# The byte loads of the expanding stages, issued by ScalarE instead of SyncE

### What does this kernel compute?

```python
def _L1_gnn_ref(X, edge_index, edge_weight):
    dst, src = (edge_index[0], edge_index[1])
    messages = edge_weight[:, None] * X[src]
    return jax.ops.segment_sum(messages, dst, num_segments=X.shape[0])
...
# layer 2: two graph convolutions, each
    h = x @ W
    msg = h[src] * norm[:, None]
    agg = jax.ops.segment_sum(msg, dst, num_segments=n_nodes)
    return agg + b
...
# layer 3
    msgs = feat[src_idx] * affine[:, None]
    agg = jax.ops.segment_sum(msgs, dst_idx, num_segments=feat.shape[0])
```

### What was edited?

ScalarE now issues the byte loads. It issues the first three of a pass ahead of its loop, and then one behind the first of each four emptyings. SyncE issues only the stores. The buffers, the slots, the bytes and the conditions of the loads stay the same. Two waits that SyncE did once ahead of the passes (for the byte and the metadata stores of the stage before) are now done by ScalarE as well.

```diff
-            def load_src(p, b, k):
-                sp.wait_ge(e_hot, b * 4 + (listed(p) + 4))
-                sp.nop(nofuse=True)
-                sp.dma_start(OHB[k], src_dram[ds(b * (4 * GROUP_ROWS), 4 * GROUP_ROWS)].partition_broadcast(P)).then_inc(s_row[k], 16)
-
...
             def expand_io(p):
-                for b in range(3):
-                    load_src(p, b, b)
-                with sp.Fori(0, SROUNDS - 1) as i:
-                    for b in range(4):
-                        load_src(p, i * 4 + (b + 3), (b + 3) % 4)
-                        for r in range(4 * b, 4 * b + 4):
-                            store_units(p, i, r)
-                for b in range(4):
-                    if b == 0:
-                        load_src(p, SROUNDS * 4 - 1, 3)
-                    for r in range(4 * b, 4 * b + 4):
-                        store_units(p, SROUNDS - 1, r)
+                with sp.Fori(0, SROUNDS) as i:
+                    for r in range(FR):
+                        store_units(p, i, r)
...
+            def load_src(p, b, k):
+                act.wait_ge(e_hot, b * 4 + (listed(p) + 4))
+                act.dma_start(OHB[k], src_dram[ds(b * (4 * GROUP_ROWS), 4 * GROUP_ROWS)].partition_broadcast(P)).then_inc(s_row[k], 16)
+
             def unit_pass(p):
 
                 act.wait_ge(x_ready, p)
-                with act.Fori(0, SROUNDS) as i:
+                act.wait_ge(s_src, 16 * (SGROUPS // 4 + 1))
+                act.wait_ge(s_norow, 16)
+
+                def empty(i, r):
+                    act.wait_ge(e_mm, i * FR + (listed(p) + r + 5))
+                    act.wait_ge(s_ur[r % 4], i * 64 + 16 * (SGROUPS // 4 * (p - 2) + r // 4 + 1))
+                    act_fn(UR[:, r % 4, :], PS[2 + r % 4][:, 0:UNIT * F], ACT.Copy).then_inc(e_ev, 1)
+
+                for b in range(3):
+                    load_src(p, b, b)
+                with act.Fori(0, SROUNDS - 1) as i:
                     for r in range(FR):
-                        act.wait_ge(e_mm, i * FR + (listed(p) + r + 5))
-                        act.wait_ge(s_ur[r % 4], i * 64 + 16 * (SGROUPS // 4 * (p - 2) + r // 4 + 1))
-                        act_fn(UR[:, r % 4, :], PS[2 + r % 4][:, 0:UNIT * F], ACT.Copy).then_inc(e_ev, 1)
+                        empty(i, r)
+                        if r % 4 == 0:
+                            load_src(p, i * 4 + (r // 4 + 3), (r // 4 + 3) % 4)
+                for r in range(FR):
+                    empty(SROUNDS - 1, r)
+                    if r == 0:
+                        load_src(p, SROUNDS * 4 - 1, 3)
                 act.wait_ge(du_ready, 1)
```

### What did one profiled run look like?

One profiled execution on the slowest core, in us unless ns is written; L12 is line 12 of the kernel. 1 busy time (PEld: TensorE's weight loads), 2 busy tenths in 40 slices (PEclk: granted clock), 3 DMA queues, 4 the chain that ended last, 5 costly groups with the idle time before them and its releaser, 6 DMA issues.

```text
span 9361.0 us, 215454 instructions
## 1 busy us (share of the span) xinstructions
PE 7465.4 (80%) x45191; PEld 6232.7 (67%) x45192; DVE 5647.6 (60%) x18630; ACT 3600.8 (38%) x11359; POOL 4975.6 (53%) x5119
## 2 busy tenths in 40 slices
PE   3788888887566777777789799888998887898887
PEld 2555555555355555555589788777788776798777
DVE  5777777776744444444478644666445666545666
ACT  4555555555332222222211444000443000546996
POOL 2777777776267777777710000777101776003773
PEclk6555555555655555555589899998999998999999
DMA  3555555555122222222267587557587556686555
GB/s 106 146 152 153 153 152 152 154 144 83 26 62 66 66 66 66 66 66 66 66 199 229 179 257 251 157 157 141 162 257 229 157 157 116 218 259 207 157 157 99
DMA packets 916786, 1347.67 MB, mean 144 GB/s; under 512 B 236099, under 2 KB 728861, under 8 KB 916607
## 3 DMA queue, kind: packets, MB, share of 16 engines
q1 hardware_dynamic: 592816, 754.91, 26.5%
q0 software_dynamic: 238880, 579.40, 25.0%
q10 hardware_dynamic: 85040, 12.78, 0.8%
HBM read 810.68 MB, written 535.77 MB: 144 GB/s over the span
## 4 chain that ended last, share of the span: by engine, by line
DMA 28%; issue 26%; POOL 18%; PE 13%; DVE 8%; ACT 3%; DVEq 3%; POOLq 1%; SPq 1%; ACTq 0%
DMA units_dram<-G 13%; POOL rows_dram L667 10%; PE banks L929 10%; DMA BIG<-units_dram,idx_u 7%; DMA G<-table,idx_st 6%; POOL G L597 4%; POOL BIG L606 3%; ACT G L1205 2%; DVE AGG L1389 2%; DVEq L1373 1%; DVE Z L1412 1%; PE banks L946 1%; DMA rows_dram<-H,idx_st 1%; DVE prod L1421 1%; DVE CT L1711 1%
## 5 line engine op out<-in xcount | busy, mean ns | idle before, releaser
L606 POOL DMA_INDIRECT BIG<-units_dram,idx_u x1632 | 1606.4, 984 | 2185.3 <-issue 2062.6
L667 POOL DMA_INDIRECT rows_dram<-H,idx_st x1664 | 1611.7, 969 | 516.0 <-issue 498.5
L597 POOL DMA_INDIRECT G<-table,idx_st x1664 | 1585.1, 953 | 548.3 <-issue 393.2
L929 PE MATMUL banks<-BIG,CT 128*128 128x96 f32 x8704 | 1208.8, 286 | 177.4 <-DVE CT L1711 95.3
L929 PE MATMUL banks<-BIG,S 128*128 128x96 f32 x8704 | 1200.8, 285 | 168.3 <-DVE S L1711 84.0
L929 PEld LDWEIGHTS banks<-BIG,CT 128*128 128x128 f32 x8704 | 1076.3, 196 | 296.6 <-DVE CT L1711 235.9
L929 PEld LDWEIGHTS banks<-BIG,S 128*128 128x128 f32 x8704 | 1075.5, 196 | 277.0 <-DVE S L1711 204.8
L1205 ACT ACTIVATE G<-banks 128x384 f32<-128x384 f32 x1632 | 800.3, 491 | 876.4 <-DMA units_dram<-G 743.4
L746 PE MATMUL banks<-WE,CT 32*128 32x192 f32 x3328 | 789.2, 596 | 388.4 <-DVE Z L1412 356.4
L1711 DVE TENSOR_TENSOR CT<-iota_row,BIG 128x512 f32<-128x512 f32 x1088 | 752.2, 691 | 482.9 <-DMA BIG<-units_dram,idx_u 401.7
L1711 DVE TENSOR_TENSOR S<-iota_row,BIG 128x512 f32<-128x512 f32 x1088 | 751.5, 691 | 371.0 <-DMA BIG<-units_dram,idx_u 341.8
(11 more groups left out here) (299 smaller groups left out, 11550.5 us busy)
## 6 DMA issues: line engine op xcount, KB each, us to landing
units_dram<-G SPq DMA_DIRECT2D x1632, 192.0 KB, 3.1
rows_dram<-blank SPq DMA_DIRECT2D x182, 600.0 KB
BIG<-rows_dram SPq DMA_DIRECT2D x272, 400.0 KB, 3.7
Z<-src_dram SPq DMA_DIRECT2D x306, 256.0 KB, 4.0
BIG<-dst_dram SPq DMA_DIRECT2D x416, 128.0 KB, 3.1
CT<-in_eaT SPq DMA_DIRECT2D x1664, 16.0 KB
G<-table,idx_st POOLq DMA_INDIRECT x1664
rows_dram<-H,idx_st POOLq DMA_INDIRECT x1664, 2.4
```

What stands on the lines that cost most here:

```text
L597: return pool.indirect_dma_start(out=G[:, u, 0:width], out_offset=None, in_=src_table, in_offset=bass.IndirectOffsetOnAxis(ap=idx_st[:, u: ...
L606: pool.indirect_dma_start(out=RD[:, r % DR_SLOTS, :], out_offset=None, in_=units_dram, in_offset=bass.IndirectOffsetOnAxis(ap=idx_u[:, par ...
L667: pool.indirect_dma_start(out=rows_dram, out_offset=bass.IndirectOffsetOnAxis(ap=idx_st[:, u:u + 1], axis=0), in_=MSG[:, u, :], in_offset= ...
L929: last = mm(PS[r % 4][:, 0:F], HOT[r % 4][:, u, :], rows[u], start=(u == 0), stop=(u == UNIT - 1))
```

### How fast was the old version?

| | |
|---|---|
| median of 3 runs | 9381.93 us (9380.91 to 9385.21) |
| the profiled execution | 9362.82 us, span 9361.0 us |
| TensorE busy | 7465.4 us (80%) |
| VectorE busy | 5647.6 us (60%) |
| GpSimd busy | 4975.6 us (53%) |
| ScalarE busy | 3600.8 us (38%) |
| bytes moved | 1347.67 MB, mean 144 GB/s |
| emptyings in the expanding stages (L1205) | 1632, the first at 5282.0 us, the last at 8542.5 us |
| their busy time | 800.3 us, 491 ns each |
| idle time of ScalarE ahead of them | 876.4 us, 743.4 us of it ended by the landing of a store |

### Did it help?

Change in run time: +1.9%.

| | before | after |
|---|---|---|
| median | 9383.57 us (9380.91 to 9385.87, 4 runs) | 9560.39 us (9553.69 to 9563.52, 4 runs) |
| span of the profiled execution | 9361.0 us | 9557.8 us |
| emptyings in 5330 to 5830 us | 495 | 441 |

The change made the kernel slower: the ratio is 1.0188, with a 95% interval of 1.017 to 1.0205, or 177 us. The busy times hardly moved; TensorE had 7465.4 us and has 7474.5 us. The time is in ScalarE's waits for landings. On the page after, this is the row of the emptyings (busy time, mean ns of one, then the idle time before them and what ended it); before, they idled 876.4 us, 743.4 us of it ended by landings.

The account below looks back on a forecast made before the run. The prediction took the expanding stages to be bound by a loop between ScalarE and the stores. Of at best 122 us (0.3 us in 136 rounds of 3 stages) it counted 100 us: 9382 - 100 = 9282 us, range 9225 to 9385 us.

Parts of the forecast that it names:

- the ring of landing, emptying and issue: Three expanding stages: ScalarE refills one of four slots only once its store has landed; about 4.0 us per four groups.
- TensorE would be faster: At the first expanding stage's end, behind the last byte load, TensorE paces the work at 3.7 us per four groups.
- the load is what delays a store: In SyncE's queue the load stands ahead of the next round's first store and makes it 1.3 us later.
- The size of the possible gain: Three expanding stages: at best 0.3 us saved in each of 136 rounds per stage, 122 us.
- runs beside the stores instead of ahead of one: In ScalarE's queue the byte load no longer stands ahead of a store; 100 us counted as saved.
- landings fall below 2.95 us: Stores in the expanding stages land within 3.7 less 0.75 us, from 3.18 to 3.52 us, so TensorE sets the pace.
- a gain of 100 us: Saving counted over the three expanding stages, out of 122 us at best, as some collisions remain on engines 88% busy.
- The prediction's way to the slower side: Expanding stages: full engines and ScalarE's issue add 0.15 us per round, 60 us, giving 9442 us; chance of slower 0.12.
- The engines have no more to give: Slower side, DMA engines: the load shares them with the first stores; part of 60 us, chance of slower 0.12.
- ScalarE's issue: Slower side: issuing the load takes ScalarE 0.35 us and delays the emptyings; part of 60 us, chance of slower 0.12.

### Why was the prediction wrong?

The prediction was 9282 us with a range up to 9385 us, and faster with a chance of 0.74. The kernel took 9560.39 us, 1.88% more than before.

**What held.** That the stages are bound by the ring of landing, emptying and issue was right, and that TensorE would be faster was right: with the byte loads left out a round of four groups took 3.57 us instead of 4.04 us, and stores landed after 1.9 us. That the load is what delays a store was also right. The size of the possible gain was put too low: 122 us by the prediction, which took 3.7 us as TensorE's round from the stage's last groups, and 189 us without the loads.

**The step that failed.** The prediction said that the load, once in ScalarE's queue, "runs beside the stores instead of ahead of one", so that landings fall below 2.95 us. It looked at the queue and not at the moment. In the first expanding stage the median landing of a store rose from 3.1 to 3.6 us, and that of the first store behind a load from 3.3 to 3.8 us. The sum had this as a gain of 100 us; it was a loss of 177 us.

**The main cause.** The load left the pause. SyncE issued it behind the fourth store, when ScalarE waits for landings, so that its packets came as those of the four stores ran out. ScalarE's sequencer issues it 0.2 us after the start of the first emptying, when the pause is over, and 0.5 us ahead of that emptying's store. A load's first packet starts some 1.0 us after the load's issue. Issued in the pause, this time is filled with the last packets of the stores; issued at the pause's end, it is empty (the engines were busy 84% of the first 0.9 us behind the issue before, 29% after), and then the load and the stores come together. Engine time per round stayed at 3.25 us and idle engine time went from 0.8 to 1.3 us; times 408 rounds, this 0.5 us is 204 us, against 197 us between the spans of the two profiled executions. The evidence is the kernel before with one wait added, which holds SyncE's load to that moment: with a single queue and no change to ScalarE it took 1.0217 times as long as before (1.02 to 1.0234). There the load also holds up SyncE's issue of the first store by some 0.25 us, but counted from the load's issue that store landed after 4.2 us, and after 4.3 us in the changed kernel. The other way round, with the load still in ScalarE's queue but held until the fourth store was issued, the ratio was 1.0053 (1.0037 to 1.007).

**The rivals.** The prediction's way to the slower side had two parts. "The engines have no more to give" is refuted: they were less busy (71.5% instead of 80.8%) and used no more time per round. ScalarE's issue does push the second emptying by 0.25 us, but the loss was the same with the issue on SyncE. What may be left for the second queue by itself is the ratio 1.0053 of the kernel whose load kept its moment, in ScalarE's queue: about a quarter of the loss, and it isn't settled that even this is the queue's, as ScalarE was also held there. The clock is none: TensorE's granted clock in the first expanding stage was 1.00 before and after.

The Trainium skill says on the page "DMA: Bandwidth & Descriptors", in the section "Issuing engines are not separate DMA queues", that transfers run on the same 16 DMA engines and interleave whichever engine started them, and that issuing on several engines only saves the sequencers' time. The runs agree: engine time per round was 3.2 to 3.3 us with one queue and with two.

### What carries over to other kernels?

When a transfer is moved to another engine's queue, look first at when that engine will reach the issue, and only then at what the queue saves. In this ring of buffers, bound by landings, each turn had one pause of some 1.9 us; the side transfer did best behind the last store ahead of that pause, where the stores' packets still filled the 1.0 us until its own first packet. ScalarE, told to issue a load "behind" an emptying of 0.49 us, issued it 0.22 us after the emptying's start, and so ahead of that emptying's own store. A transfer that should come after the store needs a wait of its own there, or the engine that issues the stores.

### What did the runs show of the hardware?

- The pause moves. With the load tied to the first emptying ScalarE paused ahead of the first, tied to the fourth ahead of the fourth, and behind the first store ahead of the second. Moving the load by one store on SyncE cost 0.1%.
- Order counted most, the exact distance little. Issued 0.23 us after an emptying's start, 0.5 us ahead of its store, the load cost a ratio of 1.0198; issued 0.74 us after it, 0.02 us behind the store, 1.0074 (1.0058 to 1.0091); 0.63 us behind the store, 1.0053 (1.0037 to 1.007). The last two intervals overlap.
- A 256 KB load's first packet started some 1.0 us after its issue (medians 0.98 to 1.02 us in six of the kernels, 1.25 us where load and fourth store were issued side by side). The load issued at 5446.68 us moved nothing that the slices show until 5447.6 us, with the engines at 0 tenths for the last 0.4 us of that. A transfer issued at a pause's end did not fill it.
- With the load in a second queue, 0.63 us behind a store, that store took over 4 us to land in 20 of 116 rounds; with both in one queue and 0.66 us between them it never took more than 3.5 us in 120 rounds.
